# One-hot rows on VectorE replaced by sign rows on ScalarE for the second histogram, and the weight folds placed between the tiles

## The diff under test

For side 1 ScalarE now computes `Sign(column + 0.5 - low)`, which is +1 in the columns at or above the low part and -1 below; the accumulated product is a running count (twice the count minus the total of the row), from which the histogram comes back as a difference of neighbours and the running number without a scan. GpSimd makes the high matrix of side 1 for three tiles of four and VectorE for the fourth. The transposes come ahead of tile 90 on TensorE, their copies out of PSUM ahead of tile 94 on ScalarE (five copies instead of 18 on VectorE), the scalings after tile 110 and the last copies after tile 150 on VectorE, the folds ahead of tile 120 on TensorE. SyncE issues the small `h_tab` store ahead of the `info_s` store.

```diff
     s_ld, s_z, s_zd, s_big, s_bl, s_pe, s_v, s_d, s_w = (g.sem("wt_" + n) for n in ("ld", "z", "zd", "big", "bl", "pe", "v", "d", "w"))
     s_zh, s_cmp, s_mm, s_all, s_vec, s_deg, s_norm, s_sum, s_pre, s_row, s_out, s_turned = (
         g.sem("nn_" + n) for n in ("zh", "cmp", "mm", "all", "vec", "deg", "norm", "sum", "pre", "row", "out", "turned"))
-    s_parts, s_hi = g.sem("nn_parts"), g.sem("nn_hi")
+    s_parts, s_hi, s_sign = g.sem("nn_parts"), g.sem("nn_hi"), g.sem("nn_sign")
     PER = 8
+    TILES = T
+    by_pool = lambda t: t % 4 != 3
+    TURN_AT, COPY_AT, SCALE_AT, FOLD_AT, TAKE_AT = 90, 94, 110, 120, 150
     with ctx:
         sb = lambda n, s, d=F32: ctx.enter_context(nc.sbuf_tensor(n, s, d))
         zero = sb("wt_zero", [P, 3 * P])
...
         pq, pa, pb, p0, pp = pm[:, 0:16], pm[:, 16:16 + 2 * NH], pm[:, P:2 * P], pm[0:1, 2 * P:3 * P], pm[:, 3 * P:3 * P + 1]
         both_i = sb("nn_both", [P, 2, T], I32)
         part_i = sb("nn_part", [P, 2, 2, T], I32)
-        part = sb("nn_partf", [P, 2, 2, T])
+        part, below = sb("nn_partf", [P, 2, 2, T]), sb("nn_below", [P, T])
         lo1 = sb("nn_lo1", [P, PER, 2, HL], F16)
         hi1 = sb("nn_hi1", [P, PER, 2, P], F16)
         zh = sb("nn_zh", [P, HL], F16)
...
             sp.wait_ge(s_big, 16 * len(pieces))
             sp.dma_start(g.w1big[:, :], g.w1big_s).then_inc(s_bl, 16)
             sp.dma_start(g.w2big[:, :, :], g.w2big_s.rearrange("(k p) n -> p k n", p=P)).then_inc(s_bl, 16)
+            sp.wait_ge(s_w, 1)
+            sp.dma_start(g.h_tab[EP:EP + 1, :], g.b0_row[0:1, :]).then_inc(s_d, 16)
             sp.wait_ge(s_row, 1)
             sp.dma_start(g.info_s.rearrange("(p w) k -> p (w k)", w=HL), rows[:, :, :].rearrange("p w k -> p (w k)")).then_inc(s_out, 16)
-            sp.wait_ge(s_w, 1)
-            sp.dma_start(g.h_tab[EP:EP + 1, :], g.b0_row[0:1, :]).then_inc(s_d, 16)
             sp.wait_ge(s_out, 16)
             sp.wait_ge(s_d, 16)
 
         @block.scalar
         def _(a):
             a.preload_act_table_set("natural_log_exp_and_others")
+            a.wait_ge(s_parts, 1)
+            for t in range(TILES):
+                if t == COPY_AT:
+                    a.wait_ge(s_pe, 18)
+                    for n in range(0, 18, 4):
+                        m = min(4, 18 - n)
+                        turned = a.activation(wT[:, n:n + m, :], ps[:, n // 4, 0:m, :], ACT.Copy)
+                    turned.then_inc(s_turned, 1)
+                if t >= PER:
+                    a.wait_ge(s_mm, 2 * (t - PER) + 2)
+                a.activation(lo1[:, t % PER, 1, :], g.iota_lo[:, :], ACT.Sign, bias=below[:, t:t + 1]).then_inc(s_sign, 1)
             a.wait_ge(s_deg, 1)
             a.activation(cols[:, 0, :], cols[:, 0, :], ACT.Ln).then_inc(s_norm, 1)
             a.wait_ge(s_norm, 1)
...
         @block.gpsimd
         def _(pool):
             wait_alone(g, pool, s_parts, 1)
-            for t in range(T):
+            for t in filter(by_pool, range(TILES)):
                 if t >= PER:
                     wait_alone(g, pool, s_mm, 2 * (t - PER) + 2)
                 pool.tensor_scalar(hi1[:, t % PER, 1, :], g.iota_lo[:, 0:P], part[:, 0, 1, t:t + 1], None, ALU.is_equal).then_inc(s_hi, 1)
...
             v.memset(att[:, :, :], 0.0)
             v.memset(ones[:, :], 1.0)
             v.memset(cols[:, :, :], 0.0)
-            v.memset(line[:, :], 1.0)
             v.memset(total[:, :], 0.0)
             v.memset(zero[:, :], 0.0).then_inc(s_z, 1)
             v.memset(zh[:, :], 0.0).then_inc(s_zh, 1)
...
             v.tensor_scalar(part_i[:, 0, :, :], both_i[:, :, :], 9, None, ALU.logical_shift_right)
             c.step(v.tensor_scalar(part_i[:, 1, :, :], both_i[:, :, :], HL - 1, None, ALU.bitwise_and))
             c.step(v.tensor_copy(part[:, :, :, :], part_i[:, :, :, :]))
+            c.step(v.tensor_scalar(below[:, :], part[:, 1, 1, :], -1.0, 0.5, ALU.mult, ALU.add))
             v.sem_inc(s_parts, 1)
-            for t in range(T):
+            for t in range(TILES):
                 k = t % PER
-                for side in range(2):
-                    if t >= PER:
-                        v.wait_ge(s_mm, 2 * (t - PER) + side + 1)
-                    if side == 0:
-                        v.tensor_scalar(hi1[:, k, side, :], g.iota_lo[:, 0:P], part[:, 0, side, t:t + 1], None, ALU.is_equal)
-                    v.tensor_scalar(lo1[:, k, side, :], g.iota_lo[:, :], part[:, 1, side, t:t + 1], None, ALU.is_equal).then_inc(s_cmp, 1)
+                if t >= PER:
+                    v.wait_ge(s_mm, 2 * (t - PER) + (1 if by_pool(t) else 2))
+                v.tensor_scalar(hi1[:, k, 0, :], g.iota_lo[:, 0:P], part[:, 0, 0, t:t + 1], None, ALU.is_equal)
+                if not by_pool(t):
+                    v.tensor_scalar(hi1[:, k, 1, :], g.iota_lo[:, 0:P], part[:, 0, 1, t:t + 1], None, ALU.is_equal)
+                v.tensor_scalar(lo1[:, k, 0, :], g.iota_lo[:, :], part[:, 1, 0, t:t + 1], None, ALU.is_equal).then_inc(s_cmp, 1)
+                if t == SCALE_AT:
+                    v.wait_ge(s_ld, 16 * (len(loads) + len(heads)))
+                    c.step(v.tensor_scalar(g.b1_rows[:, :], g.b1_rows[:, :], 0.0, None, ALU.max))
+                    v.wait_ge(s_bl, 32)
+                    v.tensor_scalar(g.w1big[:, :], g.w1big[:, :], float(1 / np.sqrt(MUL)), None, ALU.mult)
+                    v.tensor_scalar(g.w2big[S:2 * S, 0, :], g.w2big[S:2 * S, 0, :], float(1 / np.sqrt(3.0)), None, ALU.mult)
+                    c.step(v.tensor_scalar(g.wfc2[:, :], g.wfc2[:, :], float(1 / np.sqrt(HID)), None, ALU.mult))
+                if t == TAKE_AT:
+                    v.wait_ge(s_pe, 18 + 3)
+                    v.tensor_copy(g.wq[:, :], pq)
+                    v.tensor_copy(g.wa[:, :], pa)
+                    v.tensor_tensor(g.bu_rows[:, :], bu[:, :], pb, ALU.subtract)
+                    v.tensor_scalar(g.b0_row[0:1, :], p0, 0.0, None, ALU.max).then_inc(s_w, 1)
             v.wait_ge(s_all, 2)
+            v.tensor_copy(total[0:HR, :], ph[0:HR, 1, HL - 1:HL]).then_inc(s_sum, 1)
             v.tensor_scalar(cols[:, 0, :], ph[0:HR, 0, :], 1.0, None, ALU.add).then_inc(s_deg, 1)
-            c.step(v.tensor_copy(hist[:, :], ph[0:HR, 1, :]))
-            v.tensor_reduce(total[0:HR, :], hist[:, :], AX.X, ALU.add).then_inc(s_sum, 1)
+            c.step(v.tensor_copy(line[:, :], ph[0:HR, 1, :]))
+            v.tensor_tensor(hist[:, 1:HL], line[:, 1:HL], line[:, 0:HL - 1], ALU.subtract)
+            v.tensor_tensor(hist[:, 0:1], line[:, 0:1], total[0:HR, :], ALU.add)
             v.wait_ge(s_pre, 1)
-            c.step(v.tensor_copy(first[:, :], pp[0:HR, :]))
-            c.step(v.tensor_tensor_scan(upto[:, :], line[:, :], hist[:, :], first[:, :], ALU.mult, ALU.add))
+            c.step(v.scalar_tensor_tensor(first[:, :], total[0:HR, :], 0.5, pp[0:HR, :], ALU.mult, ALU.add))
+            c.step(v.tensor_scalar(upto[:, :], line[:, :], 0.5, first[:, :], ALU.mult, ALU.add))
             c.step(v.scalar_tensor_tensor(cols[:, 1, :], hist[:, :], 0.5, upto[:, :], ALU.is_gt, ALU.mult))
             v.wait_ge(s_norm, 2)
             v.wait_ge(s_vec, 64)
             v.tensor_copy(rows[:, :, :].rearrange("p w k -> p k w"), cols[:, :, :]).then_inc(s_row, 1)
-            v.wait_ge(s_ld, 16 * (len(loads) + len(heads)))
-            c.step(v.tensor_scalar(g.b1_rows[:, :], g.b1_rows[:, :], 0.0, None, ALU.max))
-            v.wait_ge(s_pe, 18)
-            for n in range(18):
-                turned = v.tensor_copy(wT[:, n, :], ps[:, n // 4, n % 4, :])
-            turned.then_inc(s_turned, 1)
-            v.wait_ge(s_bl, 32)
-            v.tensor_scalar(g.w1big[:, :], g.w1big[:, :], float(1 / np.sqrt(MUL)), None, ALU.mult)
-            v.tensor_scalar(g.w2big[S:2 * S, 0, :], g.w2big[S:2 * S, 0, :], float(1 / np.sqrt(3.0)), None, ALU.mult)
-            c.step(v.tensor_scalar(g.wfc2[:, :], g.wfc2[:, :], float(1 / np.sqrt(HID)), None, ALU.mult))
-            v.wait_ge(s_pe, 18 + 3)
-            v.tensor_copy(g.wq[:, :], pq)
-            v.tensor_copy(g.wa[:, :], pa)
-            v.tensor_tensor(g.bu_rows[:, :], bu[:, :], pb, ALU.subtract)
-            v.tensor_scalar(g.b0_row[0:1, :], p0, 0.0, None, ALU.max).then_inc(s_w, 1)
 
         @block.tensor
         def _(pe):
             pe.wait_ge(s_zh, 1)
             for side in range(2):
                 pe.matmul(ph[:, side, :], zh[:, 0:P], zh[:, :], start=True, stop=False)
-            for t in range(T):
+            for t in range(TILES):
                 k = t % PER
-                for side in range(2):
-                    if side == 1:
-                        pe.wait_ge(s_hi, t + 1)
-                    pe.wait_ge(s_cmp, 2 * t + side + 1)
-                    pe.matmul(ph[:, side, :], hi1[:, k, side, :], lo1[:, k, side, :], start=False, stop=False).then_inc(s_mm, 1)
+                if t == TURN_AT:
+                    pe.wait_ge(s_z, 1)
+                    pe.wait_ge(s_ld, 16 * (len(loads) + len(heads)))
```

(38 more changed lines are left out.)

## The program it belongs to

```python
def _L0_gnn_ref(x, edge_index, W):
    loops = jnp.arange(n, dtype=edge_index.dtype)
    src = jnp.concatenate([edge_index[0], loops])
    dst = jnp.concatenate([edge_index[1], loops])
    h = x @ W
    deg = jax.ops.segment_sum(jnp.ones(src.shape, dtype=h.dtype), src, num_segments=n)
    norm = jnp.where(deg > 0, jax.lax.rsqrt(deg), jnp.zeros((), h.dtype))
    msg = h[src] * norm[src, None]
    agg = jax.ops.segment_sum(msg, dst, num_segments=n)
...
def _rgat_layer(h, src, dst, edge_type, W, q, k, b):
    xw = jnp.einsum('nf,rfg->rng', h, W)
    out_j = xw[edge_type, src]
    out_i = xw[edge_type, dst]
    logits = jax.nn.leaky_relu((out_i @ q + out_j @ k)[:, 0], NEG_SLOPE)
...
def _gat(x, W, a_src, a_dst, bias, src, dst, n_nodes, heads, out_ch):
    h = (x @ W).reshape(n_nodes, heads, out_ch)
    alpha_s = (h * a_src).sum(-1)
    alpha_d = (h * a_dst).sum(-1)
```

## Where the time went without the edit

| | |
|---|---|
| time, median of 3 runs (lowest to highest) | 3900.86 us (3898.03 to 3902.78) |
| span of the profiled execution | 3901.0 us |
| busy, whole span | PE 3032.3, DVE 3053.0, ACT 2154.6, POOL 2088.1 us |
| `nn_hi` on POOL (L486) | 200 instructions, 159.0 us, mean 814 ns |
| histogram matmuls on PE (L550) | 400 instructions, 129.1 us, mean 394 ns |

### Profiler output for the unedited kernel

One profiled execution on the slowest core, in us unless ns is written; L12 is line 12 of the kernel. 1 busy time (PEld: TensorE's weight loads), 2 busy tenths in 40 slices (PEclk: granted clock), 3 DMA queues, 4 the chain that ended last, 5 costly groups with the idle time before them and its releaser, 6 DMA issues. The chain is left out here.

```text
span 3901.0 us, 61976 instructions
## 1 busy us (share of the span) xinstructions
PE 3032.3 (78%) x13330; PEld 1722.1 (44%) x13330; DVE 3053.0 (78%) x6340; ACT 2154.6 (55%) x5748; POOL 2088.1 (54%) x2017
## 2 busy tenths in 40 slices
PE   4866657788769994679994658999979999338886
PEld 1245534444424441234442545555546666214443
DVE  6979968888868886768786757888756777779997
ACT  0059979999922221622222877777746666225554
POOL 5956657777556540067650016666655555007676
PEclk9988879989979997989997879999989999769998
DMA  2069978888822221889993974555546666214332
GB/s 58 3 183 344 352 263 261 272 268 272 244 70 71 69 66 50 234 246 276 281 269 106 299 225 116 142 141 142 142 152 195 202 199 196 78 58 115 112 113 85
DMA packets 638786, 679.64 MB, mean 174 GB/s; under 512 B 172498, under 2 KB 499774, under 8 KB 632196
## 3 DMA queue, kind: packets, MB, share of 16 engines
q1 hardware_dynamic: 590628, 575.20, 46.5%
q0 software_dynamic: 48000, 102.76, 12.0%
HBM read 385.37 MB, written 296.92 MB: 175 GB/s over the span
## 5 line engine op out<-in xcount | busy, mean ns | idle before, releaser
L1396 PE MATMUL r_pM<-r_masked,wr 128*128 128x512 f32 x1600 | 713.9, 597 | 10.7 <-DVE r_masked L1341 10.7
L1341 DVE SCALAR_TENSOR_TENSOR r_masked<-r_typ,r_hT 128x512 f32<-128x512 f32 x800 | 495.9, 690 | 131.6 <-ACT r_hT L1374 97.4
L1396 PEld LDWEIGHTS r_pM<-r_masked,wr 128*128 128x128 f32 x1600 | 295.8, 191 | 358.0 <-issue 293.4
L687 POOL DMA_INDIRECT q_rows<-nr,row_x x200 | 261.9, 1309 | 192.0 <-PE q_pT L596 131.2
L2485 POOL DMA_INDIRECT out<-o_base,o_at_o x200 | 266.1, 1331 | 134.3 <-issue 66.3
L687 POOL DMA_INDIRECT r_xs<-h_tab,r_at_s x200 | 230.5, 1153 | 87.7 <-issue 47.3
L687 POOL DMA_INDIRECT r_xs<-tab,r_at_s x200 | 212.0, 1060 | 87.9 <-issue 46.9
L687 POOL DMA_INDIRECT i_hs<-hr,i_at_s x200 | 192.1, 960 | 87.9 <-issue 47.5
L2292 ACT ACTIVATE q_eo<-q_pO,b 128x512 f32<-128x512 f32 x196 | 134.9, 688 | 172.5 <-PE q_pO L2327 136.0
L687 POOL DMA_INDIRECT e_zs<-xz,src_c x200 | 190.4, 952 | 71.1 <-issue 51.8
L1374 ACT ACTIVATE r_hT<-r_pS 128x512 f32<-128x512 f32 x100 | 59.7, 597 | 302.3 <-PE r_pS L596 302.3
(11 more groups left out here) (424 smaller groups left out, 8819.8 us busy)
## 6 DMA issues: line engine op xcount, KB each, us to landing
xz<-na_xz SPq DMA_DIRECT2D x49, 1040.0 KB, 5.8
r_typ<-vec_s SPq DMA_DIRECT2D x100, 256.0 KB
g_al<-alpha_s SPq DMA_DIRECT2D x100, 256.0 KB, 4.4
na_xz<-in_x SPq DMA_DIRECT2D x49, 512.0 KB
tab<-na_x SPq DMA_DIRECT2D x49, 512.0 KB, 5.5
e_xin<-tab SPq DMA_DIRECT2D x49, 512.0 KB
hr<-e_hh SPq DMA_DIRECT2D x49, 512.0 KB, 3.1
nr<-e_n SPq DMA_DIRECT2D x49, 512.0 KB
```

What stands on the lines that cost most here:

```text
L687: pool.indirect_dma_start(dest[:, j, :], None, table, bass.IndirectOffsetOnAxis(ap=index[:, j:j + 1], axis=0), element_offset=first).then_ ...
L1341: v.scalar_tensor_tensor(masked[:, r, :], typ[d.slot(4)][:, :], float(r), hT[d.slot(2)][:, :], ALU.is_equal, ALU.mult).then_inc(ev.mk, 1)
L1396: pe.matmul(pM[s][:, :], g.wr[:, layer * R_ + r, :], masked[:, r, :], start=(r == 0), stop=(r == R_ - 1)).then_inc(ev.mm, 1)
```

## Timing with the edit

Faster: a run takes 1.0% less time than it did.

The changed kernel took 3856.94 us (3855.54 to 3864.58, 4 runs) against 3901.82 us before (3898.03 to 3904.10, 4 runs); the ratio is 0.9897, 95% interval 0.9885 to 0.9909. It is 1.0% faster, inside the range of the forecast.

A forecast was written before the change was run, and what follows sets the result against it. The prediction took GpSimd to pace the loop; 25 us gained in the loop plus 10 behind it, less 2 for a slower start, led from 3901.82 us before to 3868 us, range 3852 to 3884.

The forecast's parts named there:

- GpSimd is the pacer at 0.79 us a tile; three tiles of four leave it 0.60.: Loop over tiles: GpSimd sets the pace; giving VectorE every fourth tile cuts the loop itself to 120 us, 39 less.
- 512-wide rows: Loop, ScalarE's new work: one 128x512 activation a tile, taken as 578 ns from the like instruction of the next stage.
- Moved work costs the loop about 14 us.: Loop: folds, transposes, copies and the wait for weights give back about 14 us, so the loop gains 25.
- ScalarE's five copies: Loop: together with the transposes, these copies cost about 3 us.
- The wait for the two large weights: Loop, VectorE's scalings: reached near 113 us, weights landing between 120 and 125; costs about 6 us beyond the buffers.
- The folds: Loop, TensorE: held about 10 us, the first group alone 6.99; eight tiles of buffer, 4.8 us, hide half.
- The part behind the loop shrinks by about 10 us.: Between loop and next stage, 23.7 us before: transposes, folds and their copies leave, saving about 10 us.
- Landing of that store and barrier: End of the stage, after the path to the `info_s` store: put at 6 us.
- 2 us for a slower start of the tiles.: Start of the tiles: a slower start takes 2 us off the summed gain of 35.
- The strongest way to a slower kernel, TensorE at half clock through the loop,: Loop: TensorE's 0.64 us a tile becomes 1.27, the loop 254 us, the time about 3985; chance of slower 0.03.

## Afterwards

### Why the prediction was right in its outcome, and which step failed

The forecast was 3868 us, range 3852 to 3884; the kernel took 3857. The main cause of the gain is that VectorE no longer makes the second one-hot row of 512 columns: in the trace the loop over 200 tiles fell from 159.5 to 129.4 us, 30 of the 42 us by which the stage got shorter; the other 12 left the end of the stage. In the kernel before, with nothing changed but that row left out after eight tiles, the loop took 123.2 us. The forecast reached its range partly by luck: its main step named the wrong cause.

- **"GpSimd is the pacer at 0.79 us a tile; three tiles of four leave it 0.60."** This step failed. GpSimd worked without a gap and 24.7 us of TensorE's waits ended with it (the row below, from the kernel before), but VectorE worked without a gap too. The 0.79 us belonged to the pair: with GpSimd left out VectorE needed 0.69 us a tile, with VectorE's second row left out GpSimd needed 0.61, and together each needed 0.79. Handing every fourth matrix to VectorE, the only thing that the change does to GpSimd's work directly, left the kernel before at 3900.77 against 3902.2 us, no difference. The step's figure of 0.60 us came close to the measured 0.615 by coincidence: the new pacer is ScalarE, whose 512-wide rows start every 0.61 us. The prediction had it at 578 ns from a like instruction of another stage.

```profile
PE nn_ph L550 <- POOL nn_hi L486: 24.7, 96, 0.3
```

- **"Moved work costs the loop about 14 us."** Mis-sized: it cost about 6.6 (the changed kernel's loop took 122.8 us without the moved weight work, 129.4 with it). ScalarE's five copies took 2.2 us, and it stood for 4.0 us when TensorE folded. The wait for the two large weights held VectorE for 5.7 us, and ScalarE did not stand in them. But TensorE did, for want of VectorE's rows, and ScalarE filled its buffers: when the folds began it had started 124 rows and TensorE had done 120 tiles, so four of the eight buffers were left to hide them. How much of the 4.0 us is owed to that no run separates. The folds were put at 10 us from a stretch in which TensorE, after 4.7 us of idling, had a granted clock of 0.50, its level of 1.2 GHz; between the tiles the first group began at 1.00, the level of 2.4 GHz, and took 3.63 us instead of 6.99. In all they held TensorE for 5.6 us (127.59 to 133.20). Behind these small products the granted clock was down to 0.50 from 132 to 134 us, and the products of the tiles started 0.42 us apart instead of 0.22.

```profile
127.59 3.63 PE L570 MATMUL wt_pm<-att_q,wt_T 128*128 128x1 f32 x32
...
133.20 0.61 PE L579 MATMUL nn_ph<-nn_lo,nn_hi 128*128 128x512 f16 x1
...
134.03 0.63 PE L579 MATMUL nn_ph<-nn_lo,nn_hi 128*128 128x512 f16 x1
```

- **"The part behind the loop shrinks by about 10 us."** Nearly right: 23.5 to 11.4, 12.1 less. The moved work took 10.9 of it (with it alone moved, the part went from 23.5 to 12.6), and 1.2 came off the path to the large store, which the forecast had left as it was: 6.1 us after the closing matmul instead of 7.4. Landing of that store and barrier took 5.2 us, put at 6.
- **"2 us for a slower start of the tiles."** Wrong: it took 5.18 us from the stage's first load to the first one-hot instruction, and 5.42 before.
- **The strongest way to a slower kernel, TensorE at half clock through the loop,** didn't come about: the granted clock was 1.00 in the undisturbed loop before and after. Its price was too high as well. The 0.64 us a tile that the forecast doubled is TensorE's busy time, spans of two products that can overlap; where rows lay ready, a tile took 0.43 us at 1.00 and 0.84 at about 0.50 (two tiles from 133.20 to 134.88 us). By that, half clock throughout would have given a loop of about 168 us, an estimate, and not 254.

The two halves are not simply added. Moving the weight work alone shortened the stage of the kernel before by 9.0 us in the trace (4 us in the median time, interval 1.2 to 8.6); on top of the sign rows it is worth 4.3, because the new pacer, ScalarE, also does the copies and waits during the folds, while before it was idle throughout the loop. And the quarter of the high matrices, worth 1.5 us of loop by itself, is worth 7.1 in the changed kernel's loop: with GpSimd making all of them that took 136.5 us, and the kernel 3869.79.

### What to carry to other kernels

Two engines that are both without a gap in a loop can each be slower than they need be; read how long the same instruction takes in a stretch where the other one waits, before putting a whole duration down to an engine. Work taken off one of such a pair can speed up the other, and work handed from one to the other can be worth nothing. When work moves into a loop, take its duration from a stretch at the clock that the loop has, and charge it to the engine that will set the pace there.

### What was not expected of the hardware

GpSimd's 128x128 instruction takes 0.61 us where VectorE waits and more than 1 us where VectorE catches up at full speed. Both stretches are in the changed kernel's timeline of GpSimd, 7 us apart (three instructions in 1.82 us, six in 6.39):

```profile
116.89 1.82 POOL L500 TENSOR_SCALAR nn_hi<-iota_lo,nn_partf 128x128 f16<-128x128 f16 x3 [0.29 <-PE nn_ph L583]
...
124.55 6.39 POOL L500 TENSOR_SCALAR nn_hi<-iota_lo,nn_partf 128x128 f16<-128x128 f16 x6 [3.39 <-PE nn_ph L583]
```

Which of the two loses is not fixed. In the loop before both did: VectorE went from 0.69 to 0.79 us a tile, GpSimd from 0.61 to 0.79. In the changed kernel with GpSimd making all high matrices, where VectorE has two instructions a tile, VectorE alone lost in the undisturbed loop: its tile took 0.61 us beside a GpSimd at 0.61, its rows a mean of 350 and 415 ns. While it caught up later in the same run, its tile took 0.45 us (eleven in 5.00 us from 129.26), and GpSimd lost instead: nine of its instructions took 8.54 us.

```profile
L525 DVE TENSOR_SCALAR nn_lo<-iota_lo,nn_partf 128x512 f16<-128x512 f16 x75 | 31.1, 415 | 0.0
...
L522 DVE TENSOR_SCALAR nn_hi<-iota_lo,nn_partf 128x128 f16<-128x128 f16 x75 | 26.2, 350 | 0.0
```

```profile
128.93 8.54 POOL L500 TENSOR_SCALAR nn_hi<-iota_lo,nn_partf 128x128 f16<-128x128 f16 x9 [5.25 <-PE nn_ph L583]
```

ScalarE's rows kept a mean of 705 to 718 ns in all three kernels that have them, whatever the other two did. The Trainium skill, page "SBUF — State Buffer", section "Who interferes with whom", says that VectorE in its two-port modes and GpSimd contend for one shared pair of ports, that the one that comes second is blocked fully, for the whole of the other's instruction, and that ScalarE and TensorE never wait. That the pair delays each other and ScalarE stays out of it agrees with the traces here; which port is behind it no run here shows. If all of VectorE's instructions here fell under that rule, blocking for whole instructions would give 0.61 + 0.69 = 1.30 us a tile, an estimate from the two runs that left one side out. The loop before took 0.79, and the measurement decides: most of a GpSimd instruction, about 0.5 us, ran beside VectorE's.
